# Expert layer of an audio tower: 256-row blocks with W1 as the stationary operand, read from parts in DRAM

### Which function is being tuned?

```python
h = relu(einsum('bsd,hd->bsh', x, Wr1) + br1)
score = einsum('bsd,ed->bse', h, Wr2) + br2
_, idx = top_k(score, K)                 # K = 2 of E = 8
...
for e in range(E):                       # D = 192, F = 768
    mid = relu(einsum('bsd,fd->bsf', x, W1[e]) + b1[e])
    ye = einsum('bsf,df->bsd', mid, W2[e]) + b2[e]
    out = out + w[..., e:e + 1] * ye
```

### Which lines change?

The experts' work is cut into 27 quads of 512 rows (each two blocks of 256 that share an expert), 8 blocks of 256 and 8 of 128: the same 132 units of 128 rows. In `up` W1 is the stationary side: 30 matmuls of 256 columns for a block of 256, whose result already has W1's outputs on its partitions; `turn_mid` and its transposes are gone, and relu is taken in the step that rounds. W1's parts no longer stay in SBUF: they are split at the start of the kernel, during the first three rounds of the pipeline, written to DRAM (1.42 MB for each expert, in pieces of 512 bytes), and read back once per quad, double or single into one of two buffers (43 times). The tables now come from 67 VectorE steps. The W2 parts are loaded and split where W1's were before. GpSimd takes the row numbers as they lie in the slot (the cast is gone) and adds twice per block of 256.

```diff
-BLOCKS = (2 * TOKENS + E * 127) // 128
+BLOCK = 256
+MOST = (2 * TOKENS + E * 127) // 128
+QUADS, DOUBLES, SINGLES = 27, 8, 8
+MORE_QUADS, MORE_DOUBLES = 6, 4
+assert 4 * QUADS + 2 * DOUBLES + SINGLES == MOST
+LARGE = 2 * QUADS + DOUBLES
+BLOCKS = LARGE + SINGLES
...
+    w1_parts = nc.dram_tensor("w1_parts", (E, 128, FC, 4, 128), F32, kind="Internal").ap()
+    b1_rows = nc.dram_tensor("b1_rows", (2, E * F), F32, kind="Internal").ap()
+    b2_rows = nc.dram_tensor("b2_rows", (2, E * C), F32, kind="Internal").ap()
...
+            SPLITS_INSIDE = {-1: (2, 3), 0: (6, 7)}
+            SPLITS_AFTER = {-2: (0, 1), -1: (4, 5)}
...
-            XT, MID, MT, Y = 0, (1, 2), (3, 4), 5
+            XT, MID, Y = 0, (1, 2, 6), (7, 5)
             UN = 4
-            LONG = 3
-            PASSES = (BLOCKS // UN - 2) // LONG
-            assert BLOCKS % UN == 0
-
-            def each_stretch(eng, stretch):
-
-                stretch(0, UN)
-                with eng.Fori(0, PASSES) as m:
-                    stretch(m * LONG + 1, LONG * UN)
-                stretch(PASSES * LONG + 1, BLOCKS - UN - PASSES * LONG * UN)
+            FIRST_BLOCKS = 6
+            PASSES = (2 * QUADS - FIRST_BLOCKS) // UN
+            assert FIRST_BLOCKS + PASSES * UN == 2 * QUADS
...
+                    self.quad = turn is not None or base < 2 * QUADS
+                    stage = base // 2 if self.quad else base - QUADS
+                    self.w = stage % 2
+                    self.w_count = stage // 2 + 1 if turn is None else turn + stage // 2 + 1
+                    self.first = not self.quad or base % 2 == 0
+                    self.last = not self.quad or base % 2 == 1
...
+                    def w1_load(e):
+                        wait(sp, w1_out, 16 * 5 * (e - 1))
+                        sp.dma_start(split[e % 2][:, 0, :], w1a[:, e, :]).then_inc(w1_raw[e % 2], 16)
+                        sp.dma_start(split[e % 2][:, 2, :], w1b[:, e, :]).then_inc(w1_raw[e % 2], 16)
+
+                    def w1_store(e):
+
+                        part = split[e % 2].rearrange("p k (c f) -> p k c f", f=128)
+                        sp.wait_ge(w1_hi, 2 * (e + 1))
+                        sp.dma_start(w1_parts[e, :, :, 0, :], part[:, 1, :, :]).then_inc(w1_out, 16)
+                        sp.dma_start(w1_parts[e, 0:CB, :, 2, :], part[0:CB, 3, :, :]).then_inc(w1_out, 16)
+                        sp.dma_start(w1_parts[e, 0:W1_ROWS, :, 3, :], part[0:W1_ROWS, 3, :, :]).then_inc(w1_out, 16)
+                        sp.wait_ge(w1_lo, 2 * (e + 1))
+                        sp.dma_start(w1_parts[e, :, :, 1, :], part[:, 0, :, :]).then_inc(w1_out, 16)
+                        sp.dma_start(w1_parts[e, CB:128, :, 2, :], part[CB:128, 2, :, :]).then_inc(w1_out, 16)
...
+                    for e in range(E):
+                        w1_store(e)
+                        if e + 2 < E:
+                            w1_load(e + 2)
+                        if e in (3, 5):
+                            load_frames(e // 2 + 1)
+                    sp.wait_ge(w1_out, 16 * 5 * E)
...
-                        sp.dma_start(w1b_hl[:, e:e + 2, :].bitcast(F32), w1b[:, e:e + 2, :]).then_inc(raw_k, 16)
-                    for e in range(0, E, 2):
-                        sp.dma_start(w1a_lo[:, e:e + 2, :].bitcast(F32), w1a[:, e:e + 2, :]).then_inc(raw_k, 16)
+                        sp.dma_start(w2_lo[:, e:e + 2, :, :].bitcast(F32), w2[:, e:e + 2, :, :]).then_inc(w2_raw, 16)
                     store_rows(PAIRS - 2)
-
-                    sp.wait_ge(wkv_vec.sem, wkv_vec.all(PAIRS))
-                    for e in range(0, E, 2):
-                        sp.dma_start(w2_lo[:, e:e + 2, :, :].bitcast(F32), w2[:, e:e + 2, :, :]).then_inc(raw_r, 16)
                     store_rows(PAIRS - 1)
...
+                    def load(b):
+
+                        wait(sp, added, 16 * b.ahead(-3).at)
+                        alone(sp)
+                        first = sp.value_load(slot_of[0:1, bass.ds(b.i, 1)], min_val=0, max_val=SPARE)
+                        sp.dma_start(xb[b.j][:, 0:b.halves, 0:ROWLEN],
+                                     slots[bass.ds(first, b.halves * 128), :].rearrange("(h p) c -> p h c", p=128)).then_inc(block_in[b.j], 16)
+
+                    def stage(b):
+
+                        wait(sp, b_y, b.ahead(-2 if b.quad or b.base == 2 * QUADS else -1).at)
+                        alone(sp)
+                        e = sp.value_load(expert_of[0:1, bass.ds(b.i, 1)], min_val=0, max_val=E - 1)
+                        dst, src = w1_s[b.w].bitcast(F32), w1_parts.rearrange("e p c k f -> p e c k f")
+                        sp.dma_start(dst[:, :, 0:3, :].rearrange("p c k f -> p c (k f)"),
+                                     src[:, bass.ds(e, 1), :, 0:3, :].rearrange("p o c k f -> p (o c) (k f)")).then_inc(w1_in[b.w], 16)
+                        sp.dma_start(dst[0:W1_ROWS, :, 3, :],
+                                     src[0:W1_ROWS, bass.ds(e, 1), :, 3, :].rearrange("p o c f -> p (o c) f")).then_inc(w1_in[b.w], 16)
+
+                    def work(b):
+                        if b.first:
+                            stage(b)
+                        if b.ahead(1).there:
+                            load(b.ahead(1))
+
+                    load(At(0))
+                    each_block(sp, work)
+                    sp.wait_ge(added, 16 * MOST)
...
-                    def up(j, n, e):
-
-                        i = n * UN + j
-                        xh, xl = x_hi[j % 2], x_lo[j % 2]
-                        pe.wait_ge(e_hi, i + 1)
-                        pe.wait_ge(e_lo, i + 1)
-                        for half in range(2):
-                            wait(pe, (e_mid0, e_mid1)[half], i)
-                            dst, cols = ps[:, MID[half], 0:F // 2], slice(half * F // 2, (half + 1) * F // 2)
-                            for k, (x_part, w_part) in enumerate((
-                                    (xh[:, 0:128], w1a_hi), (xh[:, 0:128], w1a_lo), (xh[:, 128:256], w1b_hl),
-                                    (xl[:, 0:128], w1a_hi), (xl[0:CB + 2, 128:256], w1b_hb[0:CB + 2, :, :]))):
-                                mm = pe.matmul(dst, x_part, w_part[:, bass.ds(e, 1), cols], start=(k == 0), stop=(k == 4))
-                            mm.then_inc(b_mid, 1)
-
-                    def turn_mid(j, n):
-                        i = n * UN + j
-                        for half in range(2):
-                            pe.wait_ge((e_mid0, e_mid1)[half], i + 1)
-                            wait(pe, e_thi, 2 * i)
-                            wait(pe, e_tlo, 2 * i)
-                            for c in range(FC // 2):
-                                mm = pe.transpose(ps[:, MT[half], c * 128:(c + 1) * 128],
-                                                  mid[:, (half * FC // 2 + c) * 128:(half * FC // 2 + c + 1) * 128], ident[:, :])
-                            mm.then_inc(b_midt, 1)
-
-                    def down(j, n, e):
-
-                        i = n * UN + j
-                        wait(pe, e_y, i)
-                        both, main = ps[:, Y, 0:2 * C], ps[:, Y, C:2 * C]
-
-                        for half in range(2):
-                            part = range(half * FC // 2, (half + 1) * FC // 2)
-                            pe.wait_ge(e_thi, 2 * i + half + 1)
-                            for c in part:
-                                pe.matmul(both, midt_hi[:, c, :], w2_s[:, :, bass.ds(e, 1), c, :], start=(c == 0), stop=False)
-                            pe.wait_ge(e_tlo, 2 * i + half + 1)
-                            for c in part:
-                                pe.matmul(main, midt_lo[:, c, :], w2_s[:, 1, bass.ds(e, 1), c, :], start=False, stop=False)
-                        pe.matmul(main, pick_b2[:, :], b2_rows[0:CB + 4, bass.ds(e, 1), :], start=False, stop=True).then_inc(b_y, 1)
...
+                    def turn_in(b):
+                        pe.wait_ge(e_dup, b.i + 1)
+                        wait(pe, e_hi, b.i)
+                        wait(pe, e_lo, b.i)
+                        for half in range(b.halves):
+                            pe.transpose(ps[:, XT, half * 128:(half + 1) * 128], xb[b.j][:, half, HEAD:HEAD + CA], ident[:, :])
+                        for half in range(b.halves):
+                            mm = pe.transpose(ps[:, XT, BLOCK + half * 128:BLOCK + (half + 1) * 128],
+                                              xb[b.j][:, half, HEAD + CA:ROWLEN + CB], ident[:, :])
+                        mm.then_inc(b_xt, 1)
+
+                    def up(b):
+
+                        w, n = w1_s[b.w], b.halves * 128
+                        if b.first:
+                            pe.wait_ge(w1_in[b.w], 32 * b.w_count)
+                        pe.wait_ge(e_hi, b.i + 1)
+                        pe.wait_ge(e_lo, b.i + 1)
+                        for c in range(FC):
+                            dst = ps[:, MID[c // 2], c % 2 * BLOCK:c % 2 * BLOCK + n]
```

(158 more changed lines are left out.)

386 lines of the change are left out of this document (179 added, 207 removed).

### What does the profiler show before the change?

One profiled execution on the slowest core, in us unless ns is written; L12 is line 12 of the kernel. 1 busy time (PEld: TensorE's weight loads), 2 busy tenths in 40 slices (PEclk: granted clock), 3 DMA queues, 4 the chain that ended last, 5 costly groups with the idle time before them and its releaser, 6 DMA issues.

```text
span 1242.7 us, 23239 instructions
## 1 busy us (share of the span) xinstructions
PE 1038.2 (84%) x5564; PEld 857.4 (69%) x5565; DVE 713.5 (57%) x1748; ACT 642.1 (52%) x1301; POOL 486.0 (39%) x412
## 2 busy tenths in 40 slices
PE   4776888989898977544099999999999999999996
PEld 2333555545454545332099999999999999999995
DVE  1256968687878787775444444444444444444443
ACT  2377585767676765644144444444444444444442
POOL 0001025454535463857623333333333333333333
PEclk9988878787878788666599999999999999999999
DMA  3000102020202024352213232322323233223232
GB/s 100 13 13 1 38 1 69 21 70 20 71 19 71 18 60 169 125 198 77 52 27 46 42 45 42 45 42 42 45 43 44 41 45 44 43 41 44 42 45 30
DMA packets 73122, 63.47 MB, mean 51 GB/s; under 512 B 24747, under 2 KB 68727, under 8 KB 72439
## 3 DMA queue, kind: packets, MB, share of 16 engines
q0 software_dynamic: 31296, 25.68, 14.3%
q1 hardware_dynamic: 41783, 37.27, 10.2%
HBM read 30.15 MB, written 32.57 MB: 50 GB/s over the span
## 4 chain that ended last, share of the span: by engine, by line
PE 56%; DVE 13%; issue 12%; ACT 9%; POOL 6%; DMA 2%; SPq 1%; POOLq 0%; DVEq 0%; ACTq 0%
PE ps L582 19%; PE ps L606 12%; PE ps L592 7%; PE ps L609 7%; POOL slots L846 5%; PE ps L430 5%; ACT mixed_cols L663 2%; ACT rows_s L663 2%; DMA slots<-rows_s,posu 2%; DVE wkv_cols L936 2%; DVE late_cols L988 2%; PE ps L566 2%; DVE st L903 1%; PE ps L610 1%; DVE late_cols L983 1%
## 5 line engine op out<-in xcount | busy, mean ns | idle before, releaser
L883 POOL DMA_INDIRECT out_rows<-yb,ids x132 | 206.1, 1561 | 387.8 <-DMA out_rows<-yb,ids 256.6
L846 POOL DMA_INDIRECT slots<-rows_s,posu x128 | 203.2, 1587 | 140.2 <-issue 140.2
L823 ACT ACTIVATE midt_hi<-ps 128x384 fp32r<-128x384 f32 x264 | 115.3, 489 | 233.3 <-PE ps L592 233.1
L1229 DVE SCALAR_TENSOR_TENSOR yb<-ps,xb,y_lo 128x192 f32<-128x192 f32 x132 | 55.2, 418 | 308.5 <-ACT y_lo L811 274.6
L606 PE MATMUL ps<-w_s,midt_hi 128*128 x792 | 196.0, 355 | 1.5 <-DVE yb L1229 1.5
L430 PE MATMUL ps<-mixed_cols,late_cols 128*128 128x500 f32 x336 | 165.0, 647 | 18.6 <-DVE mixed_cols L928 17.3
L430 PEld LDWEIGHTS ps<-mixed_cols,late_cols 128*128 128x128 f32 x336 | 69.6, 214 | 105.4 <-issue 100.5
L1244 DVE TENSOR_TENSOR midt_lo<-ps,midt_hi 128x384 fp32r<-128x384 f32 x264 | 133.6, 547 | 0.3 <-ACT midt_hi L823 0.3
L606 PEld LDWEIGHTS ps<-w_s,midt_hi 128*128 128x128 f32 x792 | 125.5, 189 | 4.9 <-issue 2.6
L609 PEld LDWEIGHTS ps<-w_s,midt_lo 128*128 128x128 f32 x792 | 125.5, 189 | 0.0
L609 PE MATMUL ps<-w_s,midt_lo 128*128 x792 | 125.4, 267 | 0.0
(11 more groups left out here) (177 smaller groups left out, 2029.4 us busy)
## 6 DMA issues: line engine op xcount, KB each, us to landing
xb<-slots SPq DMA_DIRECT2D x132, 98.0 KB
out_rows<-late_cols SPq DMA_DIRECT2D x8, 750.0 KB
w_s<-in_w SPq DMA_DIRECT2D x4, 1152.0 KB, 9.5
late_cols<-in_x SPq DMA_DIRECT2D x9, 390.6 KB
w1b_hl<-in_w1b SPq DMA_DIRECT2D x4, 768.0 KB, 7.3
w1a_lo<-in_w1a SPq DMA_DIRECT2D x4, 768.0 KB, 12.3
out_rows<-yb,ids POOLq DMA_INDIRECT x132, 3.5
slots<-rows_s,posu POOLq DMA_INDIRECT x128, 4.4
```

Of the source, the lines that this page charges most:

```text
L823: act.activation(midt_hi[:, half * FC // 2:(half + 1) * FC // 2, :], ps[:, MT[half], 0:F // 2].rearrange("p (c m) -> p c m", m=128), ACT.C ...
L846: pool.indirect_dma_start(out=slots, out_offset=bass.IndirectOffsetOnAxis(posu[:, k, g:g + 1], 0), in_=xrow[:, k, g, :], in_offset=None, b ...
L883: pool.indirect_dma_start(out=out, out_offset=bass.IndirectOffsetOnAxis(ids[j % 2][:, 0:1], 0), in_=yb[j % 2][:, :], in_offset=None, bound ...
```

### How long did it take before?

| what | before |
|---|---|
| median of 3 runs | 1234.5 us (1234.05 to 1238.32) |
| the profiled execution | 1244.51 us, span 1242.7 us |
| PE busy / weight loads | 1038.2 us (84%) / 857.4 us |
| VectorE / ScalarE / GpSimd busy | 713.5 / 642.1 / 486.0 us |
| mean granted TensorE clock | 0.893 |
| data moved by DMA | 63.47 MB, mean 51 GB/s |
| first W1 product of the expert part | 620.2 us |

### What was expected?

TensorE was taken to bound the expert part, half of the time. 1234.5 - 60 (blocks) + 20 (W1 reads) - 5 (between the parts) + 25 (start) gave about 1215 us; likeliest 1210, 8 in 10 between 1180 and 1240.

### Did it help?

Slower: a run takes 5.8% more time than it did.

The changed kernel took 1309.6 us (median of 4 runs, 1304.5 to 1312.7) against 1236.4 us for the kernel before in the same comparison: a ratio of 1.0585, 95% interval 1.0541 to 1.063. It is 73 us slower. (A correction to the text ahead: the 16 streams make 8 pairs in the pipeline, not 16.)

The account below looks back on a forecast made before the run.

Parts of the forecast that it names:

- the products get cheaper: Expert part: without six transposes, with 30 shorter W1 products, 256 rows take 7.85 us instead of 8.86; 62 blocks save some 60.
- the W1 reads hide behind a quad and behind a double, and cost 20 us on the singles: Expert part: a 6 us W1 read hides behind 16 or 8 us, not a single's 5; about 20 us lost over 8.
- the start: Kernel start: splitting W1 is a serial chain, eight experts at about 10 us, that ScalarE and stage R await; 25 us lost.
- between the parts: Before the expert part: last scatters, stretched to 4.56 us, give back about 10 us; the first W1 read takes half.
- The stated way to end slower: Half-rate 512-byte stores, W1 reads delaying output adds: start costs 55 us, blocks save 30, 1255 us; slower by over 0.5%: 0.13.

### Why was the prediction wrong?

The forecast was 1210 us, 26 us faster, and the kernel came out at 1309.6 us, 73 us slower. The main cause is that W1 no longer lies in SBUF: above all, its reads back hold up short transfers that the engines wait for. Without the reads the kernel took 1190.7 us, 119 less, without the split and store at the start 1259.7 us, 50 less, and without both 1146.0 us. Having W1 in DRAM costs 164 us, and all else in the change brings 93. The forecast had the shape of this sum right and three of its terms wrong.

**Right, and too small: the products get cheaper.** It was argued that the removed transposes bring more than 30 short products lose, 60 us in all, from 8.86 us to 7.85 us for 256 rows. Without the W1 reads a block took 7.69 us, so the forecast block time was off by 2%. The gain was mis-sized because the time of before was read from one repeat of 4.43 us, while 96 units of 128 rows took 442.9 us, 4.61 each, with a pause in every turn of the loop. An average over the stretch belongs there, not the best repeat. The forecast also left out that the 8 singles lose: without reads and split they took 47.4 us, where the same rows took 35.3 before. Without reads and split, the quads' 48 blocks brought 74 us and the doubles 12; some 22 us more came before the end of unit 12, and what brought those was not taken apart.

**Wrong: the W1 reads hide behind a quad and behind a double, and cost 20 us on the singles.** This is the step that failed: the forecast compared the time of a read with the time of a stage and put what the read does to other transfers at nothing. It cost 99 us more than forecast (119 against 20). The 6 us for a read was right (6.5 in the trace), and it does hide in bytes. But the reads share the DMA engines with two transfers that are short and waited for, and three things follow.
- In the doubles and singles SyncE issues the next rows' load behind the W1 read in one queue, and the load lands in 6.4 us instead of 2.5. ScalarE waits for that load between two relu steps, so the wait holds the W2 products, whose end releases the next read: a loop of one block, 14 us for a double where the products need 7.7. With the load issued ahead of the read, the kernel took 1262.8 us; with ScalarE's copy behind the relu steps, 1252.6 us; with both, 1258.2 us. Either edit cuts the loop, 47 to 57 us, and it is one loop.
- With the row load ahead of the read the 16 blocks took 149.4 us, against 110.1 us without reads. TensorE was idle for 18.0 us of them, all of it in waits for W1 (2.4 us without reads). SyncE had to wait for the adds to land before it could issue the row load (48.7 us in the doubles alone), and the read, now behind that load, came late. The other 24 of the 39 us between the two were products at the lower clock (TensorE busy 131.4 us against 107.7).
- In the quads the landing of the output adds is stretched in every second block, the one in which W1 is read, to where GpSimd waits 6.4 us for it (2.6 to 2.7 us before, none without the reads). The adds are strictly one block after the other, and the row load into a freed buffer waits for them. A block takes 8.30 us instead of 7.69, 29 us over the 48 blocks measured.

The Trainium skill, page "DMA: Bandwidth & Descriptors", section "Queues, rings and completion order", says that on each DMA engine descriptors are consumed in ring order and that the semaphore increment of a transfer lands only after every earlier write of that engine, across its queues. The trace fits both: a row load behind the read, in the same queue, lands 6.4 us after its issue, right after the read, and ahead of it 2.4 us after; and adds from GpSimd's own queue are held as well (5.3 us median in the doubles with the load ahead, 3.5 us without reads). No run here tells this ordering from a plain share of the bandwidth. The section "Issuing engines are not separate DMA queues" of the same page says that transfers of all issuing engines interleave on the same 16; the stretched adds agree with it.

**Wrong in size: the start.** A serial chain of load, round and store was forecast, 25 us. By the trace it moved the round in which stage R begins from 82.7 to 123.7 us, 41 us, and without it the kernel was 50 us faster (a run that also takes away the split's own steps and loads later frames earlier, so the chain's share of the 50 is not shown alone). The chain was estimated at 10 us for each expert, which is about what it took (from 24.45 to 35.17 us for a round of store, load and next store), and both waits were named, ScalarE's for the chain and stage R's for all of it. What was too small is how much of the chain they leave open: ScalarE stood still for 34.6 us (21.3 for W1's loads, 13.3 for the last stores) and rounded for 13.3 us, 48 us in all and not 25.

**Right: between the parts.** 10 us back from the scatters and 5 us for the first W1 read were forecast, a net of 5; the trace has 5 (first W1 product 36 us later after a start 41 us later). The four stretched scatters (4.5, 4.6, 3.0 and 3.0 us) took 1.2 us each, 10 us less in all. From the landing of the last scatter to the first W1 product it took 12.1 us where it took 5.4: a row load, issued behind the first W1 read, landed in 5.6 us. That is the same wait as in the doubles.

**The clock.** The granted clock fell to 0.78 in the doubles and 0.56 in the singles. It did not start the loss: without the reads the same products ran at 1.00 and 0.96, and with the row load ahead the doubles were back at 1.00. But it makes up much of the size. In the 16 blocks the changed kernel took 195.1 us against 110.1 us without reads; TensorE was idle for 37.1 us against 2.4, and busy for 158.0 us against 107.7 with the same products. At the lower level a W1 product of 128 columns came 0.21 us after the one before (1242.19 to 1242.40 us), at the full clock 0.11. So of the 85 us lost there, about 35 were waits and 50 products at the lower clock that followed them. In the singles the waits were only 8 of 84 us, and a single still took 10.5 us where it takes 6.1. The forecast had no such term: it priced a wait at its own length.

**The stated way to end slower** (half the store rate, W1 reads delaying the adds, 1255 us) named the delayed adds and a costlier start, but not the row load behind the read, which alone is worth about 50 us. Its sum is short as well: 1234.5 - 30 - 5 + 55 is 1255 us only without the 20 us for the reads of the main forecast.

### What carries over to other kernels?

When operands move from SBUF to DRAM, their bytes are the smaller question: list every short transfer that something waits for and that shares the engines with the large ones, and what its lateness releases in turn. A large prefetch belongs behind the small loads that are needed sooner (but where one engine issues both, the prefetch then also waits for whatever those loads wait for, here the landing of the adds), and a step that waits for a load does not belong between the steps that feed the critical engine. A prefetch that hides behind a long stage has to be checked in the short stages at the end too: here 16 of 70 blocks gave back 86 us, nearly twice what the quads had won. And where TensorE's waits bring the clock down, they cost more than their length: here 35 us of waits came with 50 us of slower products.

### What did the runs show of the hardware that was not expected?

- A W1 product of 128 moving columns, with new weights for each, came 0.11 us after the one before (1150.20 to 1150.31 us in the run without W1 reads), one of 256 columns 0.12 us (901.08 to 901.20 us in the changed kernel). Half the columns saved next to nothing, so that a single cost 6.1 us and a double of twice the rows 7.7.
- An indirect add issued from GpSimd is held by reads issued from SyncE: median landing 3.5 us without W1 reads, 5.3 us in the doubles with the row load ahead of the read, at a DMA share of 0.71.
